# A new order of an attention pair on TensorE, ScalarE and VectorE

## The chip, the core and the metric

The kernel runs on one core of a Trainium2 chip. Five engines share the work, each with a list of instructions of its own that it takes in order: TensorE multiplies matrices and turns (transposes) tiles, ScalarE applies functions such as the exponential and copies, VectorE does elementwise work and reductions, GpSimd issues the gathers and scatters of rows by index, SyncE (SP) issues most other transfers. Engines wait for each other by semaphores: an instruction raises a count, another waits until the count is high enough. TensorE writes its results to PSUM, eight banks of 512 float32 columns on 128 partitions; ScalarE and VectorE take them out. The metric is device time in microseconds (us) from launch to end; lower is better.

## What is computed

Two layers over 4096 tokens (16 sequences of 256) of width 128. Each layer normalises x, makes a token mixer s and a gate g, and adds s * silu(g). Layer 0 mixes with a recurrence and gates with a mixture of 8 experts. Layer 1, which the change touches, mixes with attention and gates with 160 small experts of which each token takes 8:

```
xn = layernorm(x)
q, k, v = (xn @ w.T + b, in 16 heads of 64, for each of wq, wk, wv)
attn = softmax(q @ k.T / sqrt(64))           # within each sequence of 256
s = (attn @ v, heads side by side) @ wo.T + bo
probs = sigmoid(xn @ router_w.T + expert_bias); top 8, weights scaled to sum 2.5
g = silu(sum over the 8 of weight * silu(xn @ w_gate[e].T) @ w_down[e].T + shared expert)
x = x + s * g
```

## The kernel before, in words

The attention of layer 1 runs in two halves of 8 sequences. Between the halves stands the expert stage: it loads rows that GpSimd's scatter sorted by expert, runs them through the experts, and stores them. Work of other stages is laid beside the attention: in the first half GpSimd scatters the tokens' rows (256 pieces) and VectorE finds expert weights; in the second half GpSimd gathers the experts' rows (256 pieces) and VectorE adds them up, four rows a step, and makes the output.

The unit of the attention is a pair of heads for one sequence: 128 columns, 8 pairs a sequence, 64 pairs a half. The order is written out by hand, one `attend` function for each engine, whose body is one step. Step p does, by function name:

- `qk_mm` (TensorE) multiplies query and key of a pair into the bank `ps_qk`, by high and low parts in three passes; `qk_out` (ScalarE) takes the high parts out, `qk_low` (VectorE) the low parts.
- `v_mm_` (TensorE) multiplies the values into the bank `ps_v`; `values_out` (VectorE) takes them out with their bias.
- `both_scores` (TensorE) multiplies the scores of both heads into two banks; two maxima (VectorE, L1708) and four exponentials with their sums (`exps`, ScalarE, L717) follow. One count, `exp_done`, tells of each exponential.
- `turn_probs` (TensorE, L1035) turns the probabilities of one head into `ps_y`, `probs_out` (ScalarE, L694) copies them out.
- `invert_sums` (VectorE) takes the reciprocal of the sums (L1676) and spreads it over 64 columns a head (L1678); `turn_rsums` (TensorE, L1044) turns that, `rsums_out` (ScalarE, L709) copies it out.
- `values` (TensorE, L1056) multiplies probabilities and values to the contexts in `ps_ctx`; `normalise` (VectorE, L1685) multiplies them by the turned reciprocals; `project` (TensorE, L1066) multiplies by the output weights, summing over the 8 pairs of a sequence; `output_out` (VectorE, L1690) takes the sum out.
- `side_work` (VectorE, L1631 in the second half) does four rows of the other stage's work a step, two and two; `output_part` (L1640 and after) makes the kernel's output in three of eight steps.

Steps overlap. Before the change, step p on TensorE makes the scores of p, turns the row sums and the second head of p - 1, projects p - 2, multiplies the values of p + 1 and the contexts of p - 1, turns the first head of p, and ends with query and key of p + 2. On VectorE the maxima of p come first, then the low parts of p + 1, side work, the normalise of p - 1, the values of p + 1, reciprocal and spread of p, side work. The first sequence of a half is written out, the other seven run in a loop.

## Time and profile before

| | us |
|---|---|
| median of three timed runs | 1820.34 |
| lowest and highest of them | 1819.57, 1821.59 |
| the profiled execution | 1821.47 |
| its span, first to last instruction | 1819.3 |
| TensorE busy in the span | 1659.5 (91%) |
| VectorE, ScalarE, GpSimd busy | 1202.1, 986.9, 660.5 |

How to read the rows further below. The page's first part gives for each engine its busy time, the share of the span and the number of instructions; PE is TensorE's matmuls, PEld its weight loads, DVE is VectorE, ACT ScalarE, POOL GpSimd. In a row of waits stand the waiting instruction, what released it, the sum of the waits in us, how many, and the longest. A row of one line gives the shortest, middle and longest duration in ns, and the start of the first and the last instruction in us. A row of windows gives for a stretch its length, then for each engine busy us and instructions, then the clock granted to TensorE as a share of full speed, the share of the DMA engines and GB/s. A row of the timeline gives start and duration in us, engine, line, operation, output<-inputs, shapes, the count of instructions merged in it, and in brackets the idle time of its engine just before, with what ended it. Names are the program's tensors: `ps_up` the scores, `ps_y` the turned probabilities, `ps_rec` the banks of query, key, values and row sums, `ps_t` contexts and projections, `top` the spread reciprocals (they lie in the space of another tensor). All times of rows are from the span's start.

### The profile page before, as it was taken

Reading aid. Unit: us, or ns where it says so; the run is one execution under the profiler, and the core shown is the slowest. Engines: PE = TensorE matmul, PEld = TensorE weight load, DVE = VectorE, ACT = ScalarE, POOL = GpSimd, SP = SyncE. Lnnn points to the kernel's source line nnn. Section 1 sums busy time; section 2 is a strip of 40 time slices with the busy share of each in tenths; the row PEclk is TensorE's granted clock in tenths of the full one; section 3 lists DMA queues with packets and bytes.
Section 4 is the critical chain, followed back from the end, with each engine's and each line's share of the span. In section 5 each row is a group of like instructions: output and inputs, shape, how many; then the busy total and the mean of one; then the engine's idle time right before and its main releaser. Section 6 shows DMA issues by size and latency. Waiting matters only on the chain.

```text
span 1819.3 us, 47701 instructions
## 1 busy us (share of the span) xinstructions
PE 1659.5 (91%) x13308; PEld 1416.6 (78%) x13309; DVE 1202.1 (66%) x4595; ACT 986.9 (54%) x3034; POOL 660.5 (36%) x679
## 2 busy tenths in 40 slices
PE   4899999999999999678999999408999989999998
PEld 2577799999999977656788888307999968888886
DVE  4464455455545466788899999304666659999998
ACT  2322244444444322446788888304555548888887
POOL 0016500000000165514566666660000047777775
PEclk9989999999999999888999999758999989999999
DMA  9901101111110011121122121116666622222221
GB/s 341 365 13 43 40 26 38 37 38 37 40 35 29 26 46 40 67 119 35 42 71 70 43 70 43 43 42 195 197 197 197 198 73 52 56 55 60 60 55 51
DMA packets 154509, 149.40 MB, mean 82 GB/s; under 512 B 17043, under 2 KB 134486, under 8 KB 154198
## 3 DMA queue, kind: packets, MB, share of 16 engines
q1 hardware_dynamic: 131828, 100.99, 17.3%
q0 software_dynamic: 21760, 46.18, 8.7%
q10 hardware_dynamic: 866, 1.58, 0.3%
q8 instruction: 25, 0.41, 0.1%
q14 instruction: 30, 0.25, 0.0%
HBM read 71.02 MB, written 77.66 MB: 82 GB/s over the span
## 4 chain that ended last, share of the span: by engine, by line
PE 84%; DVE 6%; DMA 6%; issue 2%; ACT 1%; DVEq 0%; ACTq 0%; POOL 0%; POOLq 0%; SPq 0%
PE ps_y L838 8%; PE ps_t L1056 7%; PE ps_y L1035 7%; PE ps_up L1022 6%; PE ps_rec L992 5%; PE ps_y L896 5%; PE ps_up L887 5%; PE ps_up L1121 4%; PE ps_t L1138 4%; DMA xs_dram<-xn_tok,slot 3%; PE ps_rec L1013 3%; PE ps_t L1066 3%; PE ps_t L856 3%; PE ps_t L854 3%; PE ps_rec L853 3%; PE ps_rec L851 3%
## 5 line engine op out<-in xcount | busy, mean ns | idle before, releaser
L543 POOL DMA_INDIRECT rows_g<-ys_dram,slot x256 | 246.5, 963 | 329.7 <-DMA ys_dram<-slots_y 238.2
L531 POOL DMA_INDIRECT xs_dram<-xn_tok,slot x256 | 248.0, 969 | 176.3 <-DMA xs_dram<-xn_tok,slot 85.9
L717 ACT ACTIVATE probs<-ps_up,negmax 128x256 f32<-128x256 f32 x512 | 236.2, 480 | 5.7 <-DVE negmax L1708 5.0
L838 PE MATMUL ps_y<-zeros 128*128 128x512 bf16 x746 | 218.7, 382 | 0.0
L1337 DVE SCALAR_TENSOR_TENSOR mixn<-ps_rec,cols_sb,th_r 128x16 f32<-128x16 f32 x256 | 59.7, 233 | 200.4 <-PE ps_rec L853 100.0
L1708 DVE TENSOR_REDUCE negmax<-ps_up 128x2 f32<-128x512 f32 x256 | 164.6, 684 | 33.2 <-PE ps_up L1022 31.1
L1035 PE MATMUL ps_y<-misc,probs 128*128 128x128 f32 x1024 | 161.6, 281 | 4.5 <-ACT probs L717 4.5
L694 ACT COPY probsT<-ps_y 128x512 f32<-128x512 f32 x256 | 150.1, 586 | 22.7 <-PE ps_y L1035 2.1
L1035 PEld LDWEIGHTS ps_y<-misc,probs 128*128 128x128 f32 x1024 | 113.9, 141 | 53.6 <-ACT probs L717 53.6
L601 ACT ACTIVATE th_r<-ps_rec 128x16 f32<-128x16 f32 x256 | 46.2, 181 | 189.2 <-PE ps_rec L851 189.1
L1056 PE MATMUL ps_t<-probsT,v_sb 128*64 128x256 f32 x1024 | 139.7, 391 | 0.7 <-ACT probsT L694 0.4
L1022 PE MATMUL ps_up<-kT,qT 64*128 64x256 f32 x1536 | 127.7, 300 | 0.0
L842 PEld LDWEIGHTS ps_rec<-gin,misc 128*128 128x128 f32 x514 | 98.1, 191 | 35.2 <-DVE second L1328 1.7
L1098 PE MATMUL ps_rec<-misc,xn_tok 128*128 128x128 f32 x344 | 52.0, 274 | 79.8 <-DMA xn_tok<-xs_dram 79.8
L992 PE MATMUL ps_rec<-xr,w_high 128*128 128x256 f32 x528 | 113.5, 307 | 5.0 <-DVE xr L1653 3.5
L1022 PEld LDWEIGHTS ps_up<-kT,qT 64*128 64x128 f32 x1536 | 101.1, 189 | 17.7 <-issue 0.9
L472 POOL DMA_DIRECT2D w_sb<-w x8 | 4.6, 570 | 301.1 <-PE ps_y L896 301.1
L620 ACT ACTIVATE h_sb<-ps_up,b_sb 128x256 f32<-128x256 f32 x160 | 75.7, 473 | 69.8 <-PE ps_y L896 66.6
L1685 DVE TENSOR_TENSOR ctxT<-ps_t,rsumsT 128x256 f32<-128x256 f32 x128 | 53.9, 421 | 90.2 <-PE ps_t L1056 85.4
L603 ACT ACTIVATE th_zv<-ps_t 128x32 f32<-128x32 f32 x256 | 50.5, 197 | 112.2 <-PE ps_t L856 111.7
L896 PE MATMUL ps_y<-w_sb,h_sb 128*128 128x128 f32 x640 | 110.6, 295 | 0.0
L1769 DVE TENSOR_TENSOR hidT<-ps_y,rows_g 128x512 f32<-128x512 f32 x84 | 58.1, 692 | 78.8 <-PE ps_y L1129 78.8
(250 smaller groups left out, 4492.5 us busy)
## 6 DMA issues: line engine op xcount, KB each, us to landing
xs_dram<-zeros SPq DMA_DIRECT2D x52, 512.0 KB, 5.4
xn_tok<-xs_dram SPq DMA_DIRECT2D x88, 256.0 KB, 2.8
ys_dram<-slots_y SPq DMA_DIRECT2D x84, 256.0 KB, 2.4
slots_x<-xs_dram SPq DMA_DIRECT2D x41, 128.0 KB, 2.1
ys_dram<-slots_y SPq DMA_DIRECT2D x40, 128.0 KB, 1.8
gate<-w_gate SPq DMA_DIRECT2D x1, 5120.0 KB, 16.0
down<-w_down SPq DMA_DIRECT2D x8, 640.0 KB
w_sb<-w POOLq DMA_DIRECT2D x16, 256.0 KB, 4.8
```

The source lines that it names most:

```text
L531: nc.gpsimd.indirect_dma_start(xs_dram, bass.IndirectOffsetOnAxis(ap=slot[:, n, k:k + 1], axis=0), xn_tok[:, n, :], None).then_inc(scatter ...
L543: nc.gpsimd.indirect_dma_start(rows_g[:, i % 16, :], None, ys_dram, bass.IndirectOffsetOnAxis(ap=slot[:, i // TOPK1, i % TOPK1:i % TOPK1 + ...
L694: nc.scalar.copy(probsT[:, a, :, :].rearrange("p c t -> p (c t)"), ps_y[:, a, :]) \
L717: nc.scalar.activation(probs[:, a, i, :], ps_s[a][:, T * i:T * i + T], ACT.Exp, bias=negmax[:, a, i:i + 1], accum_out=sums[:, j % 4, i, a: ...
L838: nc.tensor.matmul(ps_y[:, 1, :], warm_b[:, 0:P], warm_b[:, 0:512], start=True, stop=True)
L842: nc.tensor.matmul(ps_r[:, 0:16], ident, gin[:, 0, :, t], start=True, stop=False, skip_group_check=True)
L896: last = nc.tensor.matmul(ps_y[:, 0, P * s:P * s + P], h_sb[:, j % 2, P * s:P * s + P], w2_sb[:, wbuf, j, :], start=(j == 0 and s == 0), s ...
L992: last = nc.tensor.matmul(dst, left[a_], right[b_], start=(k == 0), stop=(k == 2))
L1022: last = nc.tensor.matmul(ps_s[a][:, T * i:T * i + T], qT[rows_a, j % 2, a_, P * i:P * i + P], kT[rows_a, j % 2, b_, :], start=(k == 0), s ...
L1035: last = nc.tensor.transpose(ps_y[:, a, T * kc + P * i:T * kc + P * i + P], probs[:, a, i, P * kc:P * kc + P], ident)
L1056: last = nc.tensor.matmul(ps_ctx[HD * a:HD * a + HD, 0:T], v_sb[:, j % 2, kc, HD * a:HD * a + HD], probsT[:, a, kc, :], start=(kc == 0), s ...
L1708: V.tensor_reduce(negmax[:, a, :], ps_s[a][:, :].rearrange("p (i t) -> p i t", i=2), AX_X, ALU.max, negate=True).then_inc(max_ready, 1)
```

## The change

Three engines get a new order within a step; the work itself stays. On TensorE query and key of p + 2 come right behind the scores, the contexts of p - 1 are followed by the turn of their row sums, which now go to the free half of the contexts' own bank, and both turns of the probabilities of p stand at the end. On ScalarE the copy of the second turned head stands first, then the exponentials, query and key, the row sums, the copy of the first turned head. On VectorE the normalise (now of p - 2) and the values (now of p) stand first, then maxima, side work, reciprocal, side work, low parts (now of p + 2), and the spread, which is a function of its own and waits for the turn of the spread before. Query and key run two pairs ahead, so two of them are made before a half begins, and the counts that are waited for shift by one.

```diff
--- before.py
+++ after.py
@@ -706,7 +706,7 @@
                 act.wait_ge(rsums_turned, p + 1)
                 if waits:
                     act.wait_ge(normed, p)
-                nc.scalar.copy(rsumsT[:, :], ps_v[:, T:2 * T]).then_inc(rsumsT_ready, 1)
+                nc.scalar.copy(rsumsT[:, :], ps_ctx[:, T:2 * T]).then_inc(rsumsT_ready, 1)
 
             def exps(p, j, a, waits):
 
@@ -722,16 +722,19 @@
                 for j in range(PAIRS):
                     p = b * PAIRS + j
                     early = first and j == 0
-                    qk_out(p + 1, (j + 1) % PAIRS, x, not early)
-                    if j == PAIRS - 2:
-                        inputs_high(b + 1, x)
+                    if j == PAIRS - 1:
+                        act.wait_ge(v_mm, p + 1 + x)
+                    if not early:
+                        probs_out(p - 1, 1, not (first and j == 1))
                     if j == PAIRS - 1:
                         copy_inputs(b + 1, x)
+                    exps(p, j, 0, not early)
+                    exps(p, j, 1, not early)
+                    qk_out(p + 2, (j + 2) % PAIRS, x, True)
+                    if j == PAIRS - 3:
+                        inputs_high(b + 1, x)
                     if not early:
                         rsums_out(p - 1, not (first and j == 1))
-                        probs_out(p - 1, 1, not (first and j == 1))
-                    exps(p, j, 0, not early)
-                    exps(p, j, 1, not early)
                     probs_out(p, 0, not early)
                     if j == 2 and x and not first:
                         gate_y1(b - HB)
@@ -750,12 +753,13 @@
                     nc.scalar.copy(xb[:, :], xnT[:, T * b0:T * b0 + T]).then_inc(xb_ready, 1)
                 else:
                     copy_inputs(0, 0)
-                qk_out(b0 * PAIRS, 0, x, False)
+                for j in range(2):
+                    qk_out(b0 * PAIRS + j, j, x, False)
                 attend(b0, x, True)
                 with act.Fori(b0 + 1, b0 + HB) as b:
                     attend(b, x, False)
+                probs_out((b0 + HB) * PAIRS - 1, 1, True)
                 rsums_out((b0 + HB) * PAIRS - 1, True)
-                probs_out((b0 + HB) * PAIRS - 1, 1, True)
                 if x == 0:
                     xT_out(0, 0)
                     nc.scalar.activation(ln_std[:, 0:1], ln_std[:, 0:1], ACT.Silu)
...
@@ -1008,7 +1012,7 @@
             def v_mm_(b, j, p, x):
                 pe.wait_ge(xb_ready, b + 1 + x)
                 if not (isinstance(p, int) and p == 0):
-                    pe.wait_ge(v_ready, p + x)
+                    pe.wait_ge(v_ready, p)
                 for i in range(2):
                     last = nc.tensor.matmul(ps_v[:, P * i:P * i + P], xb[:, P * i:P * i + P],
                                             aw[:, 2, P * j:P * j + P], start=True, stop=True)
@@ -1036,21 +1040,20 @@
                                                    probs[:, a, i, P * kc:P * kc + P], ident)
                 last.then_inc(tr_done, 1)
 
-            def turn_rsums(p, last_v):
+            def turn_rsums(p):
 
                 pe.wait_ge(recip_done, p + 1)
-                pe.wait_ge(v_ready, last_v)
                 for i in range(2):
-                    last = nc.tensor.transpose(ps_v[:, T + P * i:T + P * i + P],
+                    last = nc.tensor.transpose(ps_ctx[:, T + P * i:T + P * i + P],
                                                rsums[:, i, :, :].rearrange("p a d -> p (a d)"), ident)
                 last.then_inc(rsums_turned, 1)
 
-            def values(p, j, x, waits):
+            def values(p, j, waits):
                 if waits:
                     pe.wait_ge(normed, p)
                 for a in range(2):
                     pe.wait_ge(pt_copied[a], p + 1)
-                pe.wait_ge(v_ready, p + 1 + x)
+                pe.wait_ge(v_ready, p + 1)
                 for kc in range(2):
                     for a in range(2):
                         last = nc.tensor.matmul(ps_ctx[HD * a:HD * a + HD, 0:T],
@@ -1072,22 +1075,19 @@
                 for j in range(PAIRS):
                     p = b * PAIRS + j
                     early = first and j == 0
-                    pe.wait_ge(qk_ready, p + 1 + x)
+                    pe.wait_ge(qk_ready, p + 1 + 2 * x)
                     if not early:
                         pe.wait_ge(exp_done, p * 4)
                     both_scores(j)
-                    if not early:
-                        turn_rsums(p - 1, p + 1 + x)
-                        turn_probs(p * 2 - 1, p - 1, 1, not (first and j == 1))
+                    qk_mm(b + (j + 2) // PAIRS, (j + 2) % PAIRS, p + 2, x)
                     if not (first and j < 2):
                         project(p - 2, (j - 2) % PAIRS, None if first else b)
-                    if not early:
-                        pe.wait_ge(rsumsT_ready, p)
                     v_mm_(b + (j + 1) // PAIRS, (j + 1) % PAIRS, p + 1, x)
                     if not early:
-                        values(p - 1, (j - 1) % PAIRS, x, not (first and j == 1))
-                    turn_probs(p * 2, p, 0, not early)
-                    qk_mm(b + (j + 2) // PAIRS, (j + 2) % PAIRS, p + 2, x)
+                        values(p - 1, (j - 1) % PAIRS, not (first and j == 1))
+                        turn_rsums(p - 1)
+                    for a in range(2):
+                        turn_probs(p * 2 + a, p, a, not early)
 
             words = pair_row[:, :].bitcast(I32)
 
@@ -1167,13 +1167,12 @@
                 with pe.Fori(b0 + 1, b0 + HB) as b:
                     attend(b, x, False)
                 p = (b0 + HB) * PAIRS
-                turn_rsums(p - 1, p + 1 + x)
-                turn_probs(2 * p - 1, p - 1, 1, True)
                 project(p - 2, PAIRS - 2, None)
                 if x == 0:
-                    pe.wait_ge(qk_ready, p + 1)
+                    pe.wait_ge(qk_ready, p + 2)
                     turn_slots(0, 0, 0)
-                values(p - 1, PAIRS - 1, x, True)
+                values(p - 1, PAIRS - 1, True)
+                turn_rsums(p - 1)
                 if x == 0:
                     pe.wait_ge(gate_loaded, 16)
                     pe.wait_ge(table_loaded, 32)
...
@@ -1674,7 +1672,12 @@
 
                 dve.wait_ge(exp_done, p * 4 + 4)
                 V.reciprocal(inverse[:, :], sums[:, j % 4, :, :].rearrange("p i a -> p (i a)")).then_inc(inverse_done, 1)
+
+            def spread_sums(p, waits):
+
                 dve.wait_ge(inverse_done, p + 1)
+                if waits:
+                    dve.wait_ge(rsums_turned, p)
                 V.tensor_copy(rsums[:, :, :, :].rearrange("p i a d -> p (i a) d"),
                               inverse[:, :].unsqueeze(2).to_broadcast([P, 4, HD])).then_inc(recip_done, 1)
 
@@ -1703,21 +1706,22 @@
                 for j in range(PAIRS):
                     p = b * PAIRS + j
                     early = first and j == 0
+                    if not (first and j < 2):
+                        normalise(p - 2)
+                    values_out(p, j, x, not (first and j < 2))
+                    if j == 2 and not first:
+                        output_out(b - 1)
                     for a in range(2):
                         dve.wait_ge(scores_done, p * 2 + a + 1)
                         V.tensor_reduce(negmax[:, a, :], ps_s[a][:, :].rearrange("p (i t) -> p i t", i=2), AX_X,
                                         ALU.max, negate=True).then_inc(max_ready, 1)
-                    qk_low(p + 1, (j + 1) % PAIRS, x)
-                    if j == PAIRS - 2:
-                        inputs_low(b + 1, x)
                     side_work(b, j, x, (0, 1))
-                    if not early:
-                        normalise(p - 1)
-                    values_out(p + 1, (j + 1) % PAIRS, x, not early)
                     invert_sums(p, j)
                     side_work(b, j, x, (2, 3))
-                    if j == 1 and not first:
-                        output_out(b - 1)
+                    qk_low(p + 2, (j + 2) % PAIRS, x)
+                    if j == PAIRS - 3:
+                        inputs_low(b + 1, x)
+                    spread_sums(p, not early)
                     if x and not first and 3 <= j <= 5:
                         output_part(b - HB, j - 3)
 
@@ -1729,8 +1733,8 @@
 
             def attend_half(b0, x):
                 inputs_low(b0, x)
-                qk_low(b0 * PAIRS, 0, x)
-                values_out(b0 * PAIRS, 0, x, False)
+                for j in range(2):
+                    qk_low(b0 * PAIRS + j, j, x)
                 attend(b0, x, True)
                 if x == 0:
                     tile_table()
...
```

On VectorE, one step of the written-out first sequence of the second half stands like this before (`negmax` are the maxima, `qT` and `kT` the low parts, `xn_tok` side rows, `ctxT` the normalise, `v_sb` the values, `inverse` the reciprocal, `top` the spread):

```order
L1708 TENSOR_REDUCE negmax<-ps_up 128x2 x2
L1660 SCALAR_TENSOR_TENSOR qT<-ps_rec,acols,qT 128x256
L1660 SCALAR_TENSOR_TENSOR kT<-ps_rec,acols,kT 128x256
L1631 SCALAR_TENSOR_TENSOR xn_tok<-rows_g,w,xn_tok 128x128 x2
L1685 TENSOR_TENSOR ctxT<-ps_t,rsumsT 128x256
L1669 TENSOR_TENSOR v_sb<-ps_rec,arows 128x256
L1676 RECIPROCAL inverse<-sums 128x4
L1678 COPY top<-inverse 128x256
L1631 SCALAR_TENSOR_TENSOR xn_tok<-rows_g,w,xn_tok 128x128 x2
```

and like this now, from the normalise on:

```order
L1688 TENSOR_TENSOR ctxT<-ps_t,rsumsT 128x256
L1667 TENSOR_TENSOR v_sb<-ps_rec,arows 128x256
L1716 TENSOR_REDUCE negmax<-ps_up 128x2 x2
L1629 SCALAR_TENSOR_TENSOR xn_tok<-rows_g,w,xn_tok 128x128 x2
L1674 RECIPROCAL inverse<-sums 128x4
L1629 SCALAR_TENSOR_TENSOR xn_tok<-rows_g,w,xn_tok 128x128 x2
L1658 SCALAR_TENSOR_TENSOR qT<-ps_rec,acols,qT 128x256
L1658 SCALAR_TENSOR_TENSOR kT<-ps_rec,acols,kT 128x256
L1681 COPY top<-inverse 128x256
```

Between the maxima and the reciprocal stood the low parts, two side rows, the normalise and the values; now only two side rows stand there, and the rest follows the reciprocal.

On TensorE, a step of the same sequence before, from the scores on (`top` are the row sums, `probs` the probabilities to be turned, `ctxT` the projection, `aw,xb` the values, `probsT` the contexts, `xr` query and key):

```order
L1022 MATMUL ps_up<-kT,qT 128x256 x12
L1044 MATMUL ps_rec<-misc,top 128x128 x2
L1035 MATMUL ps_y<-misc,probs 128x128 x4
L1066 MATMUL ps_t<-aw,ctxT 128x128 x2
L1013 MATMUL ps_rec<-aw,xb 128x128 x2
L1056 MATMUL ps_t<-probsT,v_sb 64x256 x4
L1035 MATMUL ps_y<-misc,probs 128x128 x4
L992 MATMUL ps_rec<-xr,w_high 128x256 x2
L992 MATMUL ps_rec<-xr,w_low 128x256
L992 MATMUL ps_rec<-xr,w_high 128x256 x2
L992 MATMUL ps_rec<-xr,w_low 128x256
```

and now:

```order
L1026 MATMUL ps_up<-kT,qT 128x256 x12
L996 MATMUL ps_rec<-xr,w_high 128x256 x2
L996 MATMUL ps_rec<-xr,w_low 128x256
L996 MATMUL ps_rec<-xr,w_high 128x256 x2
L996 MATMUL ps_rec<-xr,w_low 128x256
L1069 MATMUL ps_t<-aw,ctxT 128x128 x2
L1017 MATMUL ps_rec<-aw,xb 128x128 x2
L1059 MATMUL ps_t<-probsT,v_sb 64x256 x4
L1047 MATMUL ps_t<-misc,top 128x128 x2
L1039 MATMUL ps_y<-misc,probs 128x128 x8
```

Query and key moved from the end of the step to just behind the scores, the row sums from behind the scores to behind the contexts and into their bank, and the two turns stand together at the end.

## Rows read from the trace of the kernel before

**Rows 1.** The page, part 1: busy us of each engine, share, instructions.

```profile
PE 1659.5 (91%) x13308; PEld 1416.6 (78%) x13309; DVE 1202.1 (66%) x4595; ACT 986.9 (54%) x3034; POOL 660.5 (36%) x679
```

**Rows 2.** Waits of TensorE over the whole span, the longest.

```profile
PE ps_rec L1098 <- DMA xn_tok<-xs_dram: 79.8, 1, 79.8
```

**Rows 3.** One line, L531: GpSimd's scatter; durations in ns, first and last start.

```profile
L531 POOL DMA_INDIRECT xs_dram<-xn_tok,slot x256: 952/957/1146, 815.3 to 1230.0; - x128
```

**Rows 4.** Windows: a stop, the wait between halves, the steady second half.

```profile
876.00:882.00 6.00, 4.10 (x25) 3.72 (x26) 4.61 (x17) 3.36 (x11) 1.92 (x2) 0.72 0.13 34
1152.00:1232.00 80.00, 3.51 (x28) 2.68 (x26) 3.19 (x15) 2.98 (x10) 49.62 (x52) 0.54 0.12 43
1500.00:1804.40 304.40, 304.31 (x2686) 249.17 (x2686) 280.72 (x765) 265.03 (x815) 224.54 (x233) 1.00 0.22 57
```

**Rows 5.** Timeline of TensorE: first and last scores of the second half.

```profile
1488.69 1.65 PE L1022 MATMUL ps_up<-kT,qT 64*128 64x256 f32 x12
...
1804.36 0.98 PE L1022 MATMUL ps_up<-kT,qT 64*128 64x256 f32 x12
```

**Rows 6.** Timeline of TensorE and ScalarE, from one pair's contexts to the next.

```profile
1657.36 1.08 PE L1056 MATMUL ps_t<-probsT,v_sb 128*64 128x256 f32 x8
...
1658.37 0.66 PE L1035 MATMUL ps_y<-misc,probs 128*128 128x128 f32 x4
...
1661.05 0.37 ACT L709 COPY rsumsT<-ps_rec 128x256 f32<-128x256 f32 x1 [0.34 <-PE ps_rec L1044]
...
1661.49 0.59 ACT L694 COPY probsT<-ps_y 128x512 f32<-128x512 f32 x1
...
1662.33 0.44 PE L1056 MATMUL ps_t<-probsT,v_sb 128*64 128x256 f32 x2
```

**Rows 7.** Timeline of VectorE, one pair, maxima to maxima.

```profile
1665.65 1.29 DVE L1708 TENSOR_REDUCE negmax<-ps_up 128x2 f32<-128x512 f32 x2
1666.86 0.47 DVE L1660 SCALAR_TENSOR_TENSOR qT<-ps_rec,acols,qT 128x256 fp32r<-128x256 f32 x1
...
1667.64 0.34 DVE L1631 SCALAR_TENSOR_TENSOR xn_tok<-rows_g,w,xn_tok 128x128 f32 x1
...
1668.41 0.42 DVE L1685 TENSOR_TENSOR ctxT<-ps_t,rsumsT 128x256 f32<-128x256 f32 x1
1668.76 0.41 DVE L1669 TENSOR_TENSOR v_sb<-ps_rec,arows 128x256 f32<-128x256 f32 x1
1669.09 0.17 DVE L1676 RECIPROCAL inverse<-sums 128x4 f32<-128x4 f32 x1
1669.29 0.29 DVE L1678 COPY top<-inverse 128x256 f32<-128x256 f32 x1
1669.50 0.85 DVE L1631 SCALAR_TENSOR_TENSOR xn_tok<-rows_g,w,xn_tok 128x128 f32 x2
1670.26 0.68 DVE L1640 SCALAR_TENSOR_TENSOR gate<-gate,xn_tok 128x512 f32<-128x512 f32 x1
1670.86 0.68 DVE L1708 TENSOR_REDUCE negmax<-ps_up 128x2 f32<-128x512 f32 x1
```

**Rows 8.** Timeline of VectorE and ScalarE, first pair of the second half.

```profile
1490.38 1.29 DVE L1708 TENSOR_REDUCE negmax<-ps_up 128x2 f32<-128x512 f32 x2 [2.99 <-PE ps_up L1022]
...
1491.11 0.47 ACT L717 ACTIVATE probs<-ps_up,negmax 128x256 f32<-128x256 f32 x1 [0.16 <-DVE negmax L1708]
...
1492.82 0.21 ACT L717 ACTIVATION_READ_ACCUMULATOR probs<-ps_up,negmax 128x1 f32 x1
```

**Rows 9.** Timeline of TensorE and VectorE around one normalise.

```profile
1796.97 1.08 PE L1056 MATMUL ps_t<-probsT,v_sb 128*64 128x256 f32 x8
...
1798.30 0.35 DVE L1631 SCALAR_TENSOR_TENSOR xn_tok<-rows_g,w,xn_tok 128x128 f32 x1 [0.15 <-DVE xn_tok L1631]
...
1798.56 0.42 DVE L1685 TENSOR_TENSOR ctxT<-ps_t,rsumsT 128x256 f32<-128x256 f32 x1
```

**Rows 10.** One line, L543: GpSimd's gather of the second half.

```profile
L543 POOL DMA_INDIRECT rows_g<-ys_dram,slot x256: 940/944/1345, 1469.1 to 1806.1; - x128
```

10 lines of the change are left out of this document (5 added, 5 removed).

## The prediction, made before the changed kernel had run

> **What bounds the kernel now.** Read the page first [rows 1]: TensorE is busy 91% of the span, more than any other engine, but a share over the whole span says nothing of the two stretches that the change touches. So the waits of TensorE come next. The longest by far is 79.8 us, once, for the rows that the expert stage loads [rows 2]. It stands at the end of the first attention half: GpSimd's scatter, which fills the buffer that those rows are loaded from, issues its last piece at 1230.0 [rows 3], and in the window from 1152 to 1232 TensorE is busy 3.5 us of 80 [rows 4]. The first half therefore has some 80 us of cover: a change of its length within that shows nowhere, in either direction. The scatter itself waits, by its code, for old turns of probabilities, one turn for two pieces; its 256 pieces from 815.3 to 1230.0 are 1.63 us apart, so it asks for a turn each 3.3 us, and TensorE makes two a pair, one each 2.5.
>
> The second half has no such cover: after it comes only the last output. From its first scores to its last it takes 1804.36 - 1488.69 = 315.67 us for 63 steps, 5.01 us a pair [rows 5]. In its steady part TensorE is busy 304.31 of 304.40 us at a granted clock of 1.00 (2.4 GHz), but VectorE 280.72 and ScalarE 265.03 [rows 4]: three engines within 13% of one another.
>
> What sets the step is a ring, to be seen in the starts of one pair [rows 6]. The contexts of one pair start at 1657.36 and of the next at 1662.33, 4.97 later. In between stand the turn of the first half of the probabilities (1658.37), query and key, scores, row sums; then ScalarE copies the row sums (1661.05), behind them in its own order the second half of the turned probabilities (1661.49, 0.59 long, ends 1662.08), and 0.25 after that copy the next contexts start. TensorE does not stand long in this ring: 0.25 of 4.97 at most, so its own work is between 4.72 and 4.97 us a pair.
>
> VectorE has room in it. One of its pairs [rows 7], from start to start: both maxima 1.21, low parts of query and key 0.78, two side rows 0.77, normalise 0.35, values 0.33, reciprocal 0.20, spread 0.21, two side rows 0.76, together 4.61. The 0.36 up to 4.97 is spare, and takes in the output part of 0.60 that this pair carries at 1670.26, by running late in some pairs and catching up in others.
>
> **The change part by part.** No instruction's size changes, and per pair none is added. What changes is what stands behind what.
>
> TensorE: row sums go behind the contexts, both turns to the end, query and key of two pairs ahead right behind the scores. ScalarE's copy of the second turned half then comes at the head of the next pair and the contexts need it much later; the ring above is gone. That is worth at most the 0.25 a pair just read, 63 x 0.25 = 16 us, and at least nothing. It pays only if no other engine needs more than TensorE's 4.72 to 4.97.
>
> VectorE does. In the new order it makes both maxima, two side rows, and then the reciprocal of the same pair's sums. Those sums exist only when ScalarE has done all four exponentials, which start from the maxima. Before, the low parts, the normalise and the values stood in between too: 1.21 + 0.78 + 0.77 + 0.35 + 0.33 = 3.44 us from the first maximum to the reciprocal, so the wait was covered. Now 1.21 + 0.77 = 1.98 us stand there. The length of maxima and exponentials when ScalarE has nothing else to do is shown by the first pair of the second half [rows 8]: first maximum at 1490.38, exponentials from 1491.11, the last sum read out at 1492.82 + 0.21 = 1493.03, 2.65 us after the start. ScalarE is free at that point of the new order too: what it still owes of the pair before (row sums, two copies of 0.59) stands behind turns that end well ahead of the next maxima. So VectorE stands 2.65 - 1.98 = 0.67 us in every pair, with everything else of the pair queued behind it: two side rows 0.76, low parts 0.78, spread 0.21, the next pair's normalise 0.35 and values 0.33, then the next maxima. The step becomes 2.65 + 0.20 + 0.76 + 0.78 + 0.21 + 0.35 + 0.33 = 5.28 us.
>
> The other added waits find their work done: the spread waits for the row-sum turn of the pair before, ScalarE's copy of the inputs for values already multiplied in the pair before. No moved step issues a DMA, and SP and GpSimd keep their order; their counts of turns and of side rows come at most a step's growth later.
>
> That VectorE lets nothing past a waiting row is seen here already [rows 9]: the contexts end at 1796.97 + 1.08 = 1798.05, their row sums were copied long before, yet VectorE stands 0.15 us up to 1798.30 for a side row and normalises only at 1798.56, behind it. The Trainium skill (PSUM — Partial Sum Buffer, section Engine vs sequencer instructions) calls the queues of ScalarE and VectorE strictly first in, first out, which the trace bears out here by that 0.15. By that rule the step is 5.28; were rows behind the reciprocal let past it, it would be the 4.61 of VectorE's work and TensorE would set the step.
>
> Can TensorE keep ahead of 5.28? The next scores need the pair's exponentials (2.65 after the first maximum), the second turn (0.66 long [rows 6]) and the scores (0.98 [rows 5]): 4.29, before the 5.28 at which VectorE asks. Yes, by about 1 us; the waits that TensorE then shows for low parts cost nothing.
>
> The special rows lose their cover. A batch has eight pairs; in seven of the eight batches VectorE also makes three output parts (0.60 each [rows 7]) and evicts an output tile, and in all eight it makes the low part of the inputs. The last two I price like the values row, which has as many elements: 0.33. They stand behind the reciprocal or ahead of the maxima, never in the 0.67 where VectorE stands, so they now add: 7 x (1.80 + 0.33) + 8 x 0.33 = 17.5 us.
>
> The sum for the second half: 63 x 5.28 + 17.5 = 350.1, against 315.7: +34.4. Ahead of the first maximum VectorE now makes two pairs' low parts (one more of 0.78, less the values row it made there, 0.33): +0.45. At the very end the row sums are turned behind the last contexts and not beside the turn: a copy of 0.37 and a turn, about +0.6. All in all +35.5. The first half grows in the same way, by no more than the second; that leaves over 40 us of its 79.8 and costs nothing. Without that cover it would cost the same again.
>
> The profiled execution took 1821.47 us, 2.2 more than its span of 1819.3, and the median of the three timed runs is 1820.34. 1821.47 + 35.5 = 1857; put on the median, 1855.8. I predict 1856.
>
> The bounds of the one cost that the trace doesn't show, VectorE's wait: below, nothing, if something covers it after all (then TensorE sets the step, next paragraph); above, 0.67 + 0.59, if ScalarE still has one copy in hand when the maxima land, 5.87 a pair and 1893 us. I take 0.67, the first pair's row, where ScalarE is as free as I expect it to be.
>
> **The rivals.** *Faster: the ring was all.* If VectorE's wait is covered (exponentials that end 0.7 us sooner than the first pair shows, or rows that pass), TensorE's own work sets the step. In the middle of 4.72 to 4.97 that is 4.85 against 5.01: 63 x 0.16 = 10 us less, 1810. GpSimd's gathers, 256 between 1469.1 and 1806.1 [rows 10], would hold it near there, since the last is issued 13 us before the end. It turns on whether the step stays under 4.97. For it: the ring is real and is cut. Against it: 2.65 against 1.98, both from rows.
>
> *No change:* the wait is half covered and takes back what the ring gave, step 5.01 with the special rows hidden. It needs 0.27 of the 0.67 to vanish and 17.5 us to find a place.
>
> *Much slower: the clock.* TensorE would stand in every pair. In the 6 us around the one long stop inside the first half the granted clock is 0.72 in the mean, and 0.54 in the 80 us of waiting [rows 4]; at the half level (1.2 GHz) the twelve scores at 1488.69 take 1.65 against 0.98 [rows 5]. At that ratio of 1.7 TensorE's 4.85 become 8.2 us, 63 x 3.2 = 200 us more, about 2020. Against it: 0.2 to 0.4 us of standing a pair is what TensorE does before, at 1.00 throughout [rows 4]. The Trainium skill (TensorE: Matmul & The Clock Gate, section Part 1: The HAM clock gate) has the half rate as the default that sustained activity lifts. By that rule a TensorE that stands more is nearer to 2020; the row of 1.00 does not show it at the standing of before.
>
> **How the numbers follow.** Forecast 0.89, faster 0.05, no change 0.04, the clock 0.02. The forecast's own range: if the special rows were hidden after all, 17.5 less, 1838; if the three hand-overs in the loop VectorE, ScalarE, VectorE cost 0.2 a pair more than the first pair shows, 13 more, 1869. A little beyond these ends lies some 0.1 of its chance. So the range is 1836 to 1870, with about 0.8 inside. A measurement of this kernel tells changes over 0.2% (3.6 us) from none. Faster by more than that: 0.05; within it: 0.04; slower: the forecast and the clock, 0.91.
>
> **What would show it.** Right: in the second half the steps from scores to scores are near 5.3 and longer, by 0.3 to 0.6, in the pairs with special rows; the reciprocal's line shows idle time of about 0.67 x 128 = 86 us, ended by ScalarE's exponentials; the low parts' line makes TensorE wait ahead of query and key; the wait of 79.8 shrinks by 15 to 40 and nothing moves behind it. Wrong: a step under 5.0, or the reciprocal without idle time, or maxima that wait for scores; a granted clock under 1.00 in the steady stretch would be the last rival.

## The result, and the profile after

The changed kernel takes 1868.25 us (median of 8 runs, 1864.75 to 1868.91); the kernel before, run beside it, takes 1819.96. The ratio is 1.0256, with a 95% interval of 1.0244 to 1.0268. The profiled execution took 1867.75 us, its span is 1866.0, 46.7 more than the span before.

Line numbers from here on are those of the kernel shown: in the changed one the maxima are L1716, the reciprocal L1674, the spread L1681, side rows L1629, low parts L1658, normalise L1688, values L1667, exponentials L717, query and key on TensorE L996, scores L1026. Page part 1 of the changed kernel [rows 1], and one window of its steady second half [rows 4]:

```profile
PE 1685.7 (90%) x13308; PEld 1408.5 (75%) x13309; DVE 1196.6 (64%) x4597; ACT 948.8 (51%) x3038; POOL 662.1 (35%) x679
...
1500.00:1850.00 350.00, 324.42 (x2725) 248.88 (x2725) 286.12 (x781) 249.80 (x829) 231.37 (x238) 1.00 0.19 50
```

TensorE, full before, now stands 25.6 of 350 us, at a clock still granted at 1.00. VectorE and ScalarE are no busier. So the step is set by waiting, and the rows of waits show which engine waits for which (the first row is the end of the first half [rows 2], the others the second half alone; engine, line, waited for: total, times, longest):

```profile
PE ps_rec L1098 <- DMA xn_tok<-xs_dram: 60.2, 1, 60.2
...
DVE inverse L1674 <- ACT probs L717: 45.3, 64, 0.7
...
PEld ps_rec L996 <- DVE kT L1658: 27.5, 56, 0.8
```

One pair of VectorE, from maxima to maxima [rows 7], and ScalarE's part of it:

```profile
1668.32 1.28 DVE L1716 TENSOR_REDUCE negmax<-ps_up 128x2 f32<-128x512 f32 x2
1669.51 0.34 DVE L1629 SCALAR_TENSOR_TENSOR xn_tok<-rows_g,w,xn_tok 128x128 f32 x1
1670.01 0.35 DVE L1629 SCALAR_TENSOR_TENSOR xn_tok<-rows_g,w,xn_tok 128x128 f32 x1 [0.15 <-DVE xn_tok L1629]
1671.07 0.18 DVE L1674 RECIPROCAL inverse<-sums 128x4 f32<-128x4 f32 x1 [0.71 <-ACT probs L717]
1671.28 0.85 DVE L1629 SCALAR_TENSOR_TENSOR xn_tok<-rows_g,w,xn_tok 128x128 f32 x2
1672.05 0.48 DVE L1658 SCALAR_TENSOR_TENSOR qT<-ps_rec,acols,qT 128x256 fp32r<-128x256 f32 x1
...
1672.83 0.28 DVE L1681 COPY top<-inverse 128x256 f32<-128x256 f32 x1
1673.03 0.42 DVE L1688 TENSOR_TENSOR ctxT<-ps_t,rsumsT 128x256 f32<-128x256 f32 x1
1673.37 0.41 DVE L1667 TENSOR_TENSOR v_sb<-ps_rec,arows 128x256 f32<-128x256 f32 x1
1673.70 1.28 DVE L1716 TENSOR_REDUCE negmax<-ps_up 128x2 f32<-128x512 f32 x2
...
1669.11 0.47 ACT L717 ACTIVATE probs<-ps_up,negmax 128x256 f32<-128x256 f32 x1 [1.17 <-DVE negmax L1716]
...
1670.83 0.21 ACT L717 ACTIVATION_READ_ACCUMULATOR probs<-ps_up,negmax 128x1 f32 x1
```

The reciprocal stands 0.71 us and starts 0.03 after the last sum is read (1670.83 + 0.21). The pair is 1673.70 - 1668.32 = 5.38 long, with no special row in it. TensorE in the same stretch, and the first and last scores of the second half [rows 5]:

```profile
1671.68 0.98 PE L1026 MATMUL ps_up<-kT,qT 64*128 64x256 f32 x12
1672.97 0.50 PE L996 MATMUL ps_rec<-xr,w_high 128*128 128x256 f32 x2 [0.31 <-DVE kT L1658]
...
1493.49 0.79 PE L1026 MATMUL ps_up<-kT,qT 64*128 64x256 f32 x4
...
1848.62 0.98 PE L1026 MATMUL ps_up<-kT,qT 64*128 64x256 f32 x12
```

Scores end at 1672.66 and the maxima that read them start at 1673.70: TensorE is a full us ahead and is the one that waits. The 46.7 us divide so: the 63 steps of the second half 355.13 against 315.67, +39.5; its start 1493.49 against 1488.69, +4.8; from the last scores to the end 17.4 against 14.9, +2.4.

### The profile page after: what moved, and what is told of

Read it like the earlier page. It is cut to its first block, busy times and chain, and to the rows that moved or that the text cites. A ratio compares the mean times of both kernels' runs of the same rounds, so it can differ in the third digit from the quotient of the medians.

```text
span 1866.0 us, 47754 instructions
## 1 busy us (share of the span) xinstructions
PE 1685.7 (90%) x13308; PEld 1408.5 (75%) x13309; DVE 1196.6 (64%) x4597; ACT 948.8 (51%) x3038; POOL 662.1 (35%) x679
## 4 chain that ended last, share of the span: by engine, by line
PE 49%; DVE 19%; issue 12%; ACT 11%; DMA 6%; DVEq 2%; ACTq 1%; POOL 1%; POOLq 0%; SPq 0%
ACT probs L717 9%; PE ps_y L842 7%; PE ps_y L900 5%; PE ps_up L891 5%; DVE negmax L1716 4%; PE ps_up L1121 4%; PE ps_t L1138 4%; PE ps_t L860 3%; PE ps_rec L857 3%; PE ps_t L858 3%; PE ps_rec L855 3%; DMA xs_dram<-xn_tok,slot 2%; PE ps_rec L1098 2%; PE ps_y L1129 2%; PE ps_t L849 2%
## 5 line engine op out<-in xcount | busy, mean ns | idle before, releaser
L543 POOL DMA_INDIRECT rows_g<-ys_dram,slot x256 | 248.5, 971 | 352.8 <-DMA ys_dram<-slots_y 241.2
L717 ACT ACTIVATE probs<-ps_up,negmax 128x256 f32<-128x256 f32 x512 | 235.5, 472 | 188.0 <-DVE negmax L1716 188.0
L531 POOL DMA_INDIRECT xs_dram<-xn_tok,slot x256 | 247.8, 968 | 178.0 <-DMA xs_dram<-xn_tok,slot 94.8
L1716 DVE TENSOR_REDUCE negmax<-ps_up 128x2 f32<-128x512 f32 x256 | 163.3, 678 | 1.3 <-PE ps_up L1026 1.3
L996 PE MATMUL ps_rec<-xr,w_high 128*128 128x256 f32 x528 | 115.3, 311 | 32.6 <-DVE kT L1658 15.1
L694 ACT COPY probsT<-ps_y 128x512 f32<-128x512 f32 x256 | 144.4, 638 | 0.7 <-PE ps_y L1039 0.7
L1039 PE MATMUL ps_y<-misc,probs 128*128 128x128 f32 x1024 | 143.2, 279 | 0.8 <-ACT probs L717 0.8
L1026 PE MATMUL ps_up<-kT,qT 64*128 64x256 f32 x1536 | 126.3, 297 | 0.0
L996 PEld LDWEIGHTS ps_rec<-xr,w_high 128*128 128x128 f32 x528 | 81.5, 192 | 59.4 <-DVE kT L1658 43.0
L1026 PEld LDWEIGHTS ps_up<-kT,qT 64*128 64x128 f32 x1536 | 99.9, 187 | 21.6 <-issue 21.6
L891 PE MATMUL ps_up<-slots_xT,w_sb 128*128 128x256 f32 x320 | 108.5, 421 | 0.0
L1098 PE MATMUL ps_rec<-misc,xn_tok 128*128 128x128 f32 x344 | 52.8, 278 | 60.2 <-DMA xn_tok<-xs_dram 60.2
```

What stands on the lines that cost most here:

```text
L531: nc.gpsimd.indirect_dma_start(xs_dram, bass.IndirectOffsetOnAxis(ap=slot[:, n, k:k + 1], axis=0), xn_tok[:, n, :], None).then_inc(scatter ...
L543: nc.gpsimd.indirect_dma_start(rows_g[:, i % 16, :], None, ys_dram, bass.IndirectOffsetOnAxis(ap=slot[:, i // TOPK1, i % TOPK1:i % TOPK1 + ...
L694: nc.scalar.copy(probsT[:, a, :, :].rearrange("p c t -> p (c t)"), ps_y[:, a, :]) \
L717: nc.scalar.activation(probs[:, a, i, :], ps_s[a][:, T * i:T * i + T], ACT.Exp, bias=negmax[:, a, i:i + 1], accum_out=sums[:, j % 4, i, a: ...
L891: nc.tensor.matmul(ps_up[j % 2][:, 0:256], w1_sb[:, wbuf, P * j:P * j + P], slots0_xT[:, :], start=True, stop=True).then_inc(up_ready, 1)
L996: last = nc.tensor.matmul(dst, left[a_], right[b_], start=(k == 0), stop=(k == 2))
```

## The experiments

Eight of them edit the changed kernel, two the kernel before. Ratios are to the kernel before, in runs on the same chip.

**All side rows ahead of the reciprocal.**

```
-  side_work(b, j, x, (0, 1)); invert_sums(p, j); side_work(b, j, x, (2, 3))
+  side_work(b, j, x, (0, 1, 2, 3)); invert_sums(p, j)
```

> The changed kernel, but VectorE makes all four side rows ahead of the reciprocal, none behind it. Theory (VectorE stands in its queue for the pair's own exponentials): the stand at the reciprocal goes from 45.3 us in the second half to nearly nothing, but the low parts behind it then meet ScalarE's copies of query and key, which end 3.45 us after the first maximum (1656.61 to 1660.06). A plain step becomes 3.45 + 0.03 + 0.79 + 0.20 + 0.33 + 0.33 = 5.13 in place of 5.39: 63 x 0.26 = 16 us less, about 1852, and the low parts show some 0.45 x 64 = 29 us of idle time ended by ScalarE's copies. Rival 1, the whole stand vanishes: VectorE's step is its work of 4.68, TensorE's 4.85 sets the pace, 63 x 0.54 = 34 us less, about 1834. Rival 2, VectorE only stands because something else sets the step: no change, 1868.

Measured: 1853.08 us, ratio 1.0177 (1.0155 to 1.0200). A plain pair of VectorE, two starts of maxima and the low part between:

```profile
1613.02 1.28 DVE L1716 TENSOR_REDUCE negmax<-ps_up 128x2 f32<-128x512 f32 x2
1616.51 0.48 DVE L1658 SCALAR_TENSOR_TENSOR qT<-ps_rec,acols,qT 128x256 fp32r<-128x256 f32 x1 [0.36 <-ACT kT L686]
...
1618.16 1.28 DVE L1716 TENSOR_REDUCE negmax<-ps_up 128x2 f32<-128x512 f32 x2
```

The pair is 5.14, where 5.13 was expected. The stand did not vanish. It moved to the next thing that VectorE needs of ScalarE, the copies of query and key, and gave back 0.24 of its 0.71.

**All side rows behind the reciprocal.**

```
-  side_work(b, j, x, (0, 1)); invert_sums(p, j); side_work(b, j, x, (2, 3))
+  invert_sums(p, j); side_work(b, j, x, (0, 1, 2, 3))
```

> The changed kernel, but VectorE makes all four side rows behind the reciprocal, none ahead of it. Theory (VectorE's stand sets the step): the stand grows by the two rows that leave it, 0.49 + 0.27 = 0.76 a pair, to about 1.48, and the step with it: 63 x 0.76 = 48 us more, about 1916; the reciprocal's idle time in the second half goes from 45.3 to about 94. The first half grows too, by 63 x 0.61 = 38 (its rows are shorter), which is under the 60.2 that TensorE still waits at its end, so that nothing behind it moves and that wait shrinks to about 22. Rival 1, VectorE stands only because TensorE or the transfers set the step: no change, 1868. Rival 2, the cover of the first half gives out earlier than its 60.2 (the scatter waits for turns): 10 to 40 us more on top, 1926 to 1956.

Measured: 1943.05 us, ratio 1.0672 (1.0650 to 1.0693). The direction is right, the size is not: 75 us over the changed kernel and not 48. VectorE's rows, GpSimd's beside the spread, and the wait at the end of the first half:

```profile
1703.22 0.18 DVE L1674 RECIPROCAL inverse<-sums 128x4 f32<-128x4 f32 x1 [1.48 <-ACT probs L717]
1703.44 0.35 DVE L1629 SCALAR_TENSOR_TENSOR xn_tok<-rows_g,w,xn_tok 128x128 f32 x1
1703.95 1.34 DVE L1629 SCALAR_TENSOR_TENSOR xn_tok<-rows_g,w,xn_tok 128x128 f32 x3 [0.16 <-DVE xn_tok L1629]
1705.21 0.48 DVE L1658 SCALAR_TENSOR_TENSOR qT<-ps_rec,acols,qT 128x256 fp32r<-128x256 f32 x1
...
1706.00 0.49 DVE L1681 COPY top<-inverse 128x256 f32<-128x256 f32 x1
1706.41 0.41 DVE L1688 TENSOR_TENSOR ctxT<-ps_t,rsumsT 128x256 f32<-128x256 f32 x1
...
1705.43 0.94 POOL L543 DMA_INDIRECT rows_g<-ys_dram,slot  x1 [0.30 <-DVE xn_tok L1629]
...
PE ps_rec L1098 <- DMA xn_tok<-xs_dram: 12.4, 1, 12.4
```

The stand is the 1.48 expected. What was not: four side rows in one chain, each adding to what the one ahead wrote, take 1.77 (1703.44 to 1705.21) and not twice 0.76; and here the spread holds VectorE 0.41 (1706.00 to 1706.41) and not 0.20. The first comes in every pair, the second in 43 of the 64 pairs of the second half: 63 x 0.25 + 43 x 0.21 = 25 us. From first to last scores the second half takes 428.17, 73 more than in the changed kernel, and 73 less the expected 48 is that 25. The second rival falls: 12.4 us of cover are left, and from the last scatter to the first gather it is 242.1 us, as in the changed kernel. So the first half did grow, and that cost nothing.

**Special rows into the stand.** Output parts and the output tile move between the first two side rows and the reciprocal.

> The changed kernel, but VectorE makes the three output parts and the output tile of a batch between the first two side rows and the reciprocal, where it stands 0.71 us a pair, and not behind the low parts or ahead of the maxima. Theory (special rows cost their full length because they lie outside the stand): 7 x (3 x 0.60 + 0.33) = 14.9 us less, about 1853; steps with an output part fall from 5.98 to about 5.4. Rival, they cost because of what they wait for or because the engine is full there: no change, 1868, and the steps stay near 6.

Measured: 1855.95 us, ratio 1.0197 (1.0174 to 1.0220). Two starts of maxima over a pair that carries an output part (L1714 here):

```profile
1705.02 1.28 DVE L1714 TENSOR_REDUCE negmax<-ps_up 128x2 f32<-128x512 f32 x2
1710.41 1.28 DVE L1714 TENSOR_REDUCE negmax<-ps_up 128x2 f32<-128x512 f32 x2
```

The pair is 5.39 long, no longer than a plain one: inside the stand a row of 0.60 costs nothing. From first to last scores the second half falls to 1834.03 - 1492.21 = 341.8, by 13.3 of the expected 14.9.

**Last contexts ahead of the wait.** At the end of the first half:

```
   project(p - 2, PAIRS - 2, None)
+  values(p - 1, PAIRS - 1, True); turn_rsums(p - 1)
   if x == 0:
       pe.wait_ge(qk_ready, p + 2); turn_slots(0, 0, 0)
-  values(p - 1, PAIRS - 1, True); turn_rsums(p - 1)
```

> The changed kernel, but at the end of the first half TensorE makes the last contexts and the row-sum turn ahead of its wait for the expert rows, not behind it; the steps are untouched. Theory (the row-sum copy stands ahead of the first expert copy in ScalarE's queue, and TensorE stands 1.09 us for it at half rate): the second of the first two expert products, 9.30 us after the end of the wait in the changed kernel and 6.58 in the kernel before, comes back to about 6 or less, the second half starts 3 us sooner (1490.5 for 1493.5), about 1865. Rival, the expert stage is held by its transfers, so that the late start is taken up: no change, 1868.

Measured: 1865.22 us, ratio 1.0239 (1.0219 to 1.0259); by time alone this can't be told from the changed kernel. The traces tell more. TensorE's rows of the changed kernel after the wait, and under them the last scatter and first gather, of the changed kernel and then of this one:

```profile
1236.65 1.08 PE L1098 MATMUL ps_rec<-misc,xn_tok 128*128 128x128 f32 x4 [60.22 <-DMA xn_tok<-xs_dram]
1237.66 1.98 PE L1059 MATMUL ps_t<-probsT,v_sb 128*64 128x256 f32 x8
1239.57 0.69 PE L1047 MATMUL ps_t<-misc,top 128*128 128x128 f32 x2
1241.35 2.07 PE L1121 MATMUL ps_up<-gate,slots_xT 128*128 x8 [1.09 <-ACT slots_xT L744]
...
L531 POOL DMA_INDIRECT xs_dram<-xn_tok,slot x256: 952/958/1131, 815.2 to 1231.3; - x128
...
L543 POOL DMA_INDIRECT rows_g<-ys_dram,slot x256: 938/947/1070, 1473.4 to 1832.7; - x128
```

```profile
L531 POOL DMA_INDIRECT xs_dram<-xn_tok,slot x256: 952/958/1126, 813.8 to 1233.9; - x128
...
L543 POOL DMA_INDIRECT rows_g<-ys_dram,slot x256: 939/947/1138, 1473.4 to 1834.2; - x128
```

From the last scatter to the first gather it is 239.1 us before [rows 3, 10], 242.1 in the changed kernel, 239.5 here; the second expert product starts 6.58, 9.30 and 6.50 after the end of the wait. In the changed kernel the row sums had come to stand behind the contexts that follow the wait, which run at half rate there (1.98 against 1.08), and ScalarE's copy of the row sums ahead of the first expert copy. In the kernels of this study with this edit that stretch is 239.0 to 239.6, in those of the new order without it 240.6 to 242.5. The expected start of the second half, 1490.5, did not come all the same. In the profiled execution it is 1494.55: the scatter ended 2.6 later than in the changed kernel, and from the first gather to the first scores it took 21.15 and not 20.05, which this edit does not touch.

**The inverse a pair later.** VectorE inverts and spreads the sums of pair p - 1 between the side rows of pair p.

```
   side_work(b, j, x, (0, 1))
-  invert_sums(p, j)
+  if not early:
+      invert_sums(p - 1, (j - 1) % PAIRS); spread_sums(p - 1, ...)
   side_work(b, j, x, (2, 3))
   qk_low(p + 2, (j + 2) % PAIRS, x)
-  spread_sums(p, not early)
```

> The changed kernel, but VectorE inverts and spreads the sums of a pair behind the next pair's maxima and first two side rows, not behind its own; TensorE, which turns them behind the next pair's contexts, needs them no sooner. Theory (the one thing that sets the step is VectorE's stand for sums that are not ready): the reciprocal's idle time, 45.3 us in the second half, goes to nothing; from the first maximum VectorE reaches the low parts at 1.21 + 0.77 + 0.41 + 0.77 = 3.16, and there waits for ScalarE's copies of query and key till 3.48. A plain step is 3.48 + 0.79 + 0.33 + 0.33 = 4.93; with the special rows, still uncovered, 63 x 4.93 + 17.5 = 328 for the second half in place of 355: about 1841. Rival, something else than VectorE holds the step above 5.3: 1860 or more.

Measured: 1838.67 us, ratio 1.0083 (1.0067 to 1.0100). Two starts of scores over a plain pair:

```profile
1663.09 0.98 PE L1026 MATMUL ps_up<-kT,qT 64*128 64x256 f32 x12
1668.05 0.97 PE L1026 MATMUL ps_up<-kT,qT 64*128 64x256 f32 x12
```

The step is 4.96, where 4.93 was expected. Taking VectorE's request away from its own pair takes some 30 of the 48 us back; the special rows, which lengthen a step by some 0.6 in this kernel too, are most of the rest.

**And query and key between the exponentials**, with the last contexts ahead of the wait.

```
   exps(p, j, 0, not early)
+  qk_out(p + 2, (j + 2) % PAIRS, x, True)
   exps(p, j, 1, not early)
-  qk_out(p + 2, (j + 2) % PAIRS, x, True)
```

> The kernel with the late inverse, in which ScalarE also copies query and key between the two halves of the exponentials, so that the low parts find them ready, and with the last contexts and row-sum turn of the first half ahead of the wait for the expert rows. Theory: VectorE now stands for nothing, its plain step is its work, 4.68, and with the special rows 63 x 4.68 + 17.5 = 312, just over TensorE's 63 x 4.85 = 306; so some 314 for the second half, and with 2.6 for the end of the first half about 1824, no better than the kernel before, because the special rows fill VectorE. Rival, the new order itself costs (a plain step over 5.1 with VectorE not standing): 1835 or more.

Measured: 1833.19 us, ratio 1.0055 (1.0038 to 1.0071). Plain steps and a wait of TensorE's weight loads between 1500 and 1800:

```profile
1665.25 0.98 PE L1026 MATMUL ps_up<-kT,qT 64*128 64x256 f32 x12
1670.37 0.98 PE L1026 MATMUL ps_up<-kT,qT 64*128 64x256 f32 x12
...
PEld ps_y L1039 <- ACT probs L717: 11.0, 52, 0.4
```

The theory fell, and the rival's condition is met: 5.12 in every plain pair. But the cause is not the new order. The turns of the probabilities now wait 0.2 us a pair for the second exponentials, which the two copies push back: from the start of the turns to the next scores it is 1.13 (1664.12 to 1665.25), against 0.97 in the kernel of the last experiment below (1668.60 to 1669.57), and that 0.16 is the difference between 5.12 and 4.96. It is a ring of this experiment's own making.

**The spread on ScalarE.** Built from the last: ScalarE spreads ahead of its exponentials, VectorE writes values behind the maxima, TensorE multiplies the next values behind the row sums.

> The kernel without VectorE's stands, in which ScalarE, which waits for the maxima in every pair, also spreads the inverted sums, ahead of the exponentials; VectorE inverts them at the head of its pair and writes the values behind the maxima, and TensorE multiplies the next values behind the row-sum turn. Theory (VectorE's work is then the bound, and the spread is 0.21 to 0.40 of it): VectorE needs 63 x 4.45 + 17.5 = 298, TensorE's 63 x 4.85 = 306 sets the second half at about 308: 1818. Rival, the moved pieces make a new ring through ScalarE: 1825 or more.

Measured: 1838.81 us, ratio 1.0081 (1.0064 to 1.0098), as the rival has it. VectorE now waits for scores, and the steps are again 5.12. Two rows of a pair whose scores start at 1623.37 and the next ones at 1628.49:

```profile
1624.38 1.29 DVE L1717 TENSOR_REDUCE negmax<-ps_up 128x2 f32<-128x512 f32 x2 [0.86 <-PE ps_up L1035]
...
1627.90 0.42 PEld L1048 LDWEIGHTS ps_y<-misc,probs 128*128 128x128 f32 x4 [0.17 <-ACT probs L724]
```

They belong to a ring: the maxima wait for the scores, the exponentials follow the maxima, the turn of the second head waits for the second exponentials (0.10 to 0.18 in every pair between 1545 and 1800), and the next scores stand behind the turn. The copies of query and key, which stand between the exponentials in this kernel too, make that ring 0.71 us longer (1626.10 to 1626.81). By these rows it is they that hold the 5.12; no run takes back this one edit alone.

**The ring in the old order.** TensorE turns the probabilities ahead of the row sums, and ScalarE copies in that order.

> The kernel before, in which TensorE turns the second half of the probabilities ahead of the row sums and ScalarE copies them in that order, so that the row-sum copy no longer stands in the ring that sets the step; VectorE is as before. Theory (the ring was worth at most 0.25 a pair): at most 63 x 0.25 = 16 us less, and since VectorE's special rows then fill its spare time, more likely 3 to 10: 1810 to 1817. Rival, the ring did not set the step, VectorE and TensorE were full anyway: within 3 us of 1820.

Measured: 1856.44 us, ratio 1.0197 (1.0163 to 1.0231): neither theory nor rival, as neither had it slower. The next pair's values on TensorE:

```profile
1664.12 0.71 PE L1013 MATMUL ps_rec<-aw,xb 128*128 128x128 f32 x4 [0.28 <-ACT rsumsT L709]
```

In the old order the row sums share a bank with the values, which therefore wait for the row-sum copy; swapped, that copy stands behind one of 0.59. From the projection to the values it is 0.89 where it was 0.45 before, most of the growth of the step from 4.97 to 5.47.

**Contexts ahead of values, in the old order.** This is the ring experiment with one more edit, shown here alone:

```
+  values(p - 1, (j - 1) % PAIRS, x, not (first and j == 1))
   pe.wait_ge(rsumsT_ready, p)
   v_mm_(b + (j + 1) // PAIRS, (j + 1) % PAIRS, p + 1, x)
-  values(p - 1, (j - 1) % PAIRS, x, not (first and j == 1))
```

> The kernel before with the copies swapped as in the ring experiment, but TensorE also multiplies the contexts ahead of the next pair's values, so that those no longer stand behind the row-sum copy ahead of them. Theory (in the ring experiment the next values waited for the row-sum copy, which had gone behind the longer copy; the ring itself was worth little because TensorE's own groups, start to start, sum to 4.92 in the old order): TensorE no longer waits ahead of the values, steps of 4.90 to 4.97, 0 to 5 us less than the kernel before, ratio 0.997 to 1.000. Rival, the ring was worth the whole 0.25: 10 to 16 us less, ratio 0.991 to 0.995.

Measured: 1835.22 us, ratio 1.0078 (1.0059 to 1.0097). Contexts:

```profile
1662.07 1.08 PE L1056 MATMUL ps_t<-probsT,v_sb 128*64 128x256 f32 x8 [0.21 <-ACT probsT L694]
```

Theory and rival both fell. The values no longer stand between the turn and the contexts to cover the copy of the second turned half, TensorE waits 0.21 for it, and the steps are 5.24. The old order had that place filled; neither of these two ways cuts its ring at a gain.

**Everything covered, in the new order.** The first, third and fourth experiments together, with the spread on ScalarE and its other work in the changed kernel's order.

> The changed kernel with everything covered that the runs so far priced: all four side rows ahead of the reciprocal, the output parts and the output tile between them, the spread of the inverted sums made by ScalarE at the head of the next pair, and the last contexts of the first half ahead of the wait for the expert rows. Theory: from the first maximum VectorE meets the low parts at 3.48, and needs 3.48 + 0.79 + 0.33 + 0.33 = 4.93 a pair, so that TensorE's own groups in the new order, 4.96 as the late-inverse kernel shows them in its plain pairs, set the step; the inputs' low part is still uncovered: 63 x 4.96 + 8 x 0.33 = 315, as long as the kernel before takes: ratio 0.998 to 1.003. Rival, the new order has room that VectorE hid: ratio 0.995 or less. Second rival, ScalarE's added copy of 0.37 makes it the bound: ratio 1.005 or more.

Measured: 1821.08 us, ratio 0.9995 (0.9986 to 1.0004). Plain steps:

```profile
1664.61 0.97 PE L1035 MATMUL ps_up<-kT,qT 64*128 64x256 f32 x12
1669.57 0.97 PE L1035 MATMUL ps_up<-kT,qT 64*128 64x256 f32 x12
```

The step is 4.96, as with the late inverse; in the kernel before it is 4.97 [rows 6]. From 1500 to 1800 TensorE's matmuls wait 0.6 us in all, so 4.96 is TensorE's own need in this order; VectorE, which still waits up to 0.4 a pair for ScalarE's copies, needs 4.94 in a plain pair. All that the change cost lies in what this kernel covers, taken together, and with it covered the new order gains nothing. No version ran faster than the kernel before by more than its measurement tells.

## Why the prediction came out as it did

Forecast 1856 (1836 to 1870), measured 1868.25: the mechanism was the one forecast, and three terms of its sum were too small. The span grew by 46.7 and not by 35.5, 11 us more. Some 5 of that lie in the steps of the second half, whose hand-overs the range had named, and the rest at the two ends, which it had not; that the time lies within the range is in part luck.

- **VectorE's stand** was forecast as 0.67 a pair and about 86 us at the reciprocal. It is 0.71 in the second half, and 45.3 there of 100.3 in both halves, the shorter side rows of the first covering less. The two experiments that move rows past the reciprocal, either way, and the late inverse show that it sets the step.
- **The step**, 5.28, is 5.38. The mis-sized term is the 2.65 from the first maximum to the sums. It came from the first pair of the half, which stands outside the loop [rows 8]; inside, the exponentials start 0.79 after the maximum and not 0.73, and the reciprocal 0.03 after the last read: 1671.07 - 1668.32 = 2.75. The rest, 2.63, came from rows of the loop [rows 7] and is exact there. On the 55 steps inside the loop the 0.10 makes 5.5 us. The first sequence, which is written out, shows the mixed sources: there the chain is 2.67 in the changed kernel too (1510.71 to 1513.38), but a plain pair only 5.13, so that over this sequence the sum was some 1 us too long. Rows of the loop would have been the better source for both parts.
- **The special rows**, 17.5, hold: an output part adds 0.60, and the third experiment takes it away.
- **The start of the second half**, forecast +0.45, is +4.8. The part that was worked out agrees: from the first gather to the first scores it is 20.1 against 19.6. But in kernels of the new order that stretch is anything from 19.5 to 21.2, so the agreement proves little. What the sum left out is the first half's end: the row sums behind the contexts were charged to the last output alone, although the same code ends both halves. There it cost 3.0 (242.1 against 239.1), and the fourth experiment gives most of it back (239.5). The remaining 1.3 is the scatter's last piece, which lies anywhere between 1226.5 and 1233.9 in the kernels of this study, and is not put down to the change.
- **The tail**, forecast +0.6, is +2.4. The sum stopped at the last scores, and the last pair's own stand comes behind them: VectorE's last maxima start 0.4 later after the scores than before, and from there to the end it is 15.4 against 13.4 (1850.64 and 1805.94 to the ends of the spans). Part of that is the clock: in this execution it fell at the last contexts, which take 1.30 and not 1.08, and the last projection 1.22 and not 0.71 (granted clock 0.51 from 1857 on). The third and the fourth experiment, which have the same tail and the same stop of 1.75 ahead of it, kept the full rate there, and their tail is 16.4. So about 1.4 of the 2.4 is the order, and 1.0 the clock of this execution.
- **The cover of the first half** is right: 60.2 is left of 79.8, so it lost 19.6, within the 15 to 40 forecast, and in the second experiment it held with 12.4 left. That nothing would move behind the wait is wrong by the 3.0 above, which comes from the order at that end and not from the length of the half.
- **The rival that the ring was all** had its condition right (2.65 against 1.98), its price wrong. It took the middle of 4.72 to 4.97 for TensorE's own work; with VectorE out of the way TensorE needs 4.96 in the new order, and no version came near 1810. The window with TensorE busy 304.31 of 304.40 us [rows 4] had left little room for the 0.25.
- **The rival of no change** did not come either: nothing of the 0.67 vanished, and the special rows found no place.
- **The rival of the half rate** did not come in the steady second half: 1.00 throughout, with stands of 0.1 to 0.9 a pair. The reason given against it was misread: before, TensorE did not stand 0.2 to 0.4 us a pair but 0.09 us in the whole window [rows 4], so that row said nothing of what standing does. The section on the hardware shows where the clock does fall.

## What to carry to other kernels

When an engine asks for the outcome of something that it started itself in the same step, the time from start to answer is a floor under its step: put its other work there, or ask a step later. Rows that are cheap in the loop are paid for once more at each end of it, so price every end. And before a freed wait is counted as a gain, sum the other engine's groups start to start in the new order; here they came to the old step.

## What the runs showed of the hardware

**The clock.** With the side rows behind the reciprocal, TensorE stands 1.2 to 1.7 us ahead of query and key in most pairs. Its rows, one stretch in the view by windows (length, then TensorE's busy time; the granted clock is third from the end) and VectorE's maxima there:

```profile
1551.23 0.98 PE L1026 MATMUL ps_up<-kT,qT 64*128 64x256 f32 x12
1553.54 0.50 PE L996 MATMUL ps_rec<-xr,w_high 128*128 128x256 f32 x2 [1.33 <-DVE kT L1658]
...
1556.96 1.81 PE L1059 MATMUL ps_t<-probsT,v_sb 128*64 128x256 f32 x8
...
1559.95 0.98 PE L1026 MATMUL ps_up<-kT,qT 64*128 64x256 f32 x12
...
1550.00:1559.00 9.00, 7.14 (x47) 5.19 (x46) 6.01 (x17) 5.21 (x19) 4.47 (x5) 0.81 0.13 36
...
1554.80 1.27 DVE L1716 TENSOR_REDUCE negmax<-ps_up 128x2 f32<-128x512 f32 x2
1561.44 1.27 DVE L1716 TENSOR_REDUCE negmax<-ps_up 128x2 f32<-128x512 f32 x2
```

After the stop of 1.33 and one more of 0.53 the same contexts take 1.81 and not 1.08; the clock is 0.81 in the mean of those 9 us, so part of them is at the half level (1.2 GHz). TensorE's step there is 8.72, yet VectorE's is 6.64, as in other plain pairs, since the scores still come in time: VectorE waits for scores nowhere in this half. Here a clock that falls on an engine that waits anyway costs nothing. The Trainium skill (TensorE: Matmul & The Clock Gate, section Part 1: The HAM clock gate) has the clock follow how busy TensorE has been; the trace agrees in that the changed kernel, with shorter stops, keeps 1.00 in its steady second half and this one does not.

**VectorE and GpSimd.** The spread is a copy that takes 0.28 us, but 0.49 in the row at 1706.00, which starts 0.57 into GpSimd's indirect transfer at 1705.43. In that kernel 45 of 128 spreads last over 0.35 us, and every one of them starts 0.57 to 0.66 into such a row; those that start up to 0.50 or from 0.74 in last under 0.35. The Trainium skill (SBUF — State Buffer, section 🔬 SBUF: two separate sides) has the two engines share a port pair that one of them locks for a whole instruction, VectorE where its operation is in a two-port mode or, against an operation of GpSimd that reads SBUF, has two inputs there. The trace agrees in that the spread is held up beside such a transfer; it differs in that this comes in a short part of the 0.94 only, and there the measurement decides. That the port pair is the cause is not shown here.
